# Early query and key placings behind the first expert rows, and the softmax multiply one unit later

**Profile.** How to read it: one execution, slowest core, us unless ns; L and a number is a source line. 1 busy time by engine, 2 the same in 40 slices (tenths; PEclk the granted TensorE clock), 3 DMA queues, 4 the chain that set the end, 5 groups by cost and what they waited for, 6 DMA issues and landing times.

```text
span 233.4 us, 4951 instructions
## 1 busy us (share of the span) xinstructions
PE 185.2 (79%) x1744; PEld 116.0 (50%) x1744; DVE 145.5 (62%) x335; ACT 112.7 (48%) x227; POOL 108.9 (47%) x192
## 2 busy tenths in 40 slices
PE   0399469939298899888888899989796989987852
PEld 0287134313097789776776344435353535443532
DVE  2953886977627524545465777878686868770254
ACT  2330315234067656444545568665657383858340
POOL 6000337771609950000000576686757567678750
PEclk9999999985579999999999999999999999998598
DMA  6997931156657994111010520101102011111111
GB/s 191 315 233 188 348 146 45 49 130 195 191 182 183 248 240 109 45 48 34 22 27 25 152 68 20 32 25 26 52 18 61 6 41 38 42 39 40 52 44 45
DMA packets 23472, 23.31 MB, mean 100 GB/s; under 512 B 4724, under 2 KB 17396, under 8 KB 23444
## 3 DMA queue, kind: packets, MB, share of 16 engines
q1 hardware_dynamic: 19304, 16.82, 25.0%
q0 software_dynamic: 3088, 5.65, 9.7%
q10 hardware_dynamic: 1056, 0.52, 0.8%
HBM read 11.21 MB, written 5.23 MB: 70 GB/s over the span
## 4 chain that ended last, share of the span: by engine, by line
PE 34%; DVE 19%; DMA 17%; POOL 11%; ACT 7%; issue 6%; SPq 4%; DVEq 1%; POOLq 0%
PE bank L1097 10%; PE wide L1087 9%; DMA rot<-inv_dram 7%; POOL xs_dram L443 7%; DVE mx L778 5%; SPq L367 4%; POOL probs_all L464 4%; DMA inv_dram<-inv 3%; PE bank L903 3%; ACT probs_all L623 3%; PE bank L1053 3%; ACT xnT L571 2%; PE bank L961 2%; DMA xs_dram<-xn,slot 2%; DMA xs<-xs_dram 2%
## 5 line engine op out<-in xcount | busy, mean ns | idle before, releaser
L464 POOL TENSOR_SCALAR_AFFINE_SELECT probs_all<-probs_all 128x512 f32<-128x512 f32 x64 | 40.0, 650 | 71.5 <-ACT probs_all L623 71.0
L623 ACT ACTIVATE probs_all<-wide 128x1536 f32<-128x1536 f32 x32 | 46.4, 1450 | 37.4 <-PE wide L993 37.2
L778 DVE TENSOR_REDUCE mx<-bank 128x2 f32<-128x512 f32 x64 | 41.1, 684 | 7.8 <-PE bank L972 7.6
L571 ACT ACTIVATE xnT<-wide,w 128x128 f32<-128x128 f32 x92 | 26.2, 368 | 16.1 <-PE wide L1087 16.1
L1053 PE MATMUL bank<-probs_all,v_all_pads 128*32 128x128 f32 (+1 forms) x512 | 28.8, 344 | 5.5 <-POOL probs_all L464 5.3
L961 PE MATMUL bank<-causal_neg,ident_b 128*128 128x256 bf16 (+1 forms) x96 | 24.7, 312 | 7.4 <-DVE mx L778 5.9
L1097 PE MATMUL bank<-w,xnT 128*128 x184 | 25.8, 283 | 4.6 <-ACT xnT L571 3.1
L1087 PE MATMUL wide<-xsT,w 128*128 128x128 f32 x184 | 26.1, 287 | 1.3 <-DVE w L804 1.3
L1097 PEld LDWEIGHTS bank<-w,xnT 128*128 128x128 f32 x184 | 22.3, 191 | 7.4 <-issue 7.4
L1087 PEld LDWEIGHTS wide<-xsT,w 128*128 128x128 f32 x184 | 23.9, 203 | 1.9 <-DVE w L804 1.8
L798 DVE TENSOR_TENSOR xnT<-bank,w 128x128 f32<-128x128 f32 x23 | 6.7, 291 | 25.1 <-PE bank L1097 25.1
(11 more groups left out here) (139 smaller groups left out, 278.0 us busy)
## 6 DMA issues: line engine op xcount, KB each, us to landing
stk<-part_early SPq DMA_DIRECT2D x24, 128.0 KB
stk<-probs_all POOLq DMA_DIRECT2D x24, 128.0 KB, 4.9
w_all<-in_W1b SPq DMA_DIRECT2D x2, 1288.0 KB, 8.7
ys_dram<-xnT SPq DMA_DIRECT2D x11, 128.0 KB, 1.9
xs_dram<-probs_all SPq DMA_DIRECT2D x5, 256.0 KB, 7.1
xs<-xs_dram SPq DMA_DIRECT2D x8, 128.0 KB, 4.2
out_rows<-low SPq DMA_DIRECT2D x8, 128.0 KB, 1.9
rot<-inv_dram SPq DMA_DIRECT2D x28, 32.0 KB
```

The lines of the kernel that those rows point to most:

```text
L464: pool.affine_select(out=rows, in_=rows, compare_op=ALU.is_ge, fill=0.0, base=0, pattern=[[0, G], [1, P]], channel_multiplier=-1).then_inc ...
L571: ins = nc.scalar.activation(hidT[t % 2][:, c * P:(c + 1) * P], p_pre[t % 2][:, c * P:(c + 1) * P], ACT.Gelu, bias=w1[t % 3][:, F + c:F + ...
L623: nc.scalar.activation(probs[s % 2], p_st[:, :], ACT.Exp, scale=float(HD) ** -0.5).then_inc(exp_done, 1)
L778: v.tensor_reduce(mx[:, pp, 1, c, uu, :], bk.rearrange("p (a n) -> p a n", n=S), AX.X, ALU.max).then_inc(sm_read, 1)
```

**Timings so far.**

| what | value |
|---|---|
| median of 3 runs | 238.2 us (235.33 to 238.41) |
| the profiled execution's own time | 235.15 us |
| its span in the trace | 233.4 us |
| PE busy | 185.2 us, 79% |
| DVE busy | 145.5 us, 62% |
| ACT busy | 112.7 us, 48% |
| POOL busy | 108.9 us, 47% |
| mean granted TensorE clock | 0.944 |
| `xs<-xs_dram` from SyncE, issue to landing | 4.2 us (median of 8) |

**Task.**

```python
xn = _layernorm(x, axis=-1)
x = x + attn_ref(xn, ...) + ffn_ref(xn, ...)
# attn_ref: q = xn @ W_q; lat = layernorm(xn @ W_dkv); k, v = lat @ W_uk, lat @ W_uv; rope on q and k
scores = jnp.where(causal, jnp.einsum('bhqd,bhkd->bhqk', q, k) / jnp.sqrt(jnp.float32(HEAD_DIM)), -jnp.inf)
out = jnp.einsum('bhqk,bhkd->bhqd', jax.nn.softmax(scores, axis=-1), v)
# out.reshape(b, t, D_MODEL) @ W_o
# ffn_ref: idx = argmax(xn @ Wr + br), gate = its softmax probability
# y = gelu(xn @ W1[idx] + b1[idx]) @ W2[idx] + b2[idx], times the gate
```

**Change tried.** SyncE waits, before its 24 placings, until the load of the first two slots has landed. In VectorE's attention loop the multiply by the inverse sums of a sequence moves from the first to the second unit of a group of four.

```diff
@@ -326,6 +326,7 @@
                 sp.wait_ge(y_copied, 2 * i + k)
                 sp.dma_start(slot_rows(ys_dram, i, k), y_sb[i % 3][:, 0:k, :]).then_inc(y_stored[i % 3], 16)
 
+            sp.wait_ge(xs_first[0], 16)
             for n, ready in enumerate((first_part, second_part, third_part)):
                 for q in (1, 0):
                     place_part(sp, q, 0, n, ready)
@@ -870,7 +871,7 @@
                         negate((s + AHEAD) // 2)
                 if g == 2 and n >= 1:
                     invert_sums(n - 1)
-                if g == 0 and n >= 2:
+                if g == 1 and n >= 2:
                     normalise(n - 2)
                 if g == 2 and n >= 2:
                     finish_rows(n - 2)
```

**After the run.** Run time went up by 6.6%.

The kernel became slower: 252.64 us (median of 4 runs, 251.59 to 253.47) against 237.08 us (4 runs). The ratio is 1.0659, with a 95% interval of 1.0561 to 1.0756. The profiled execution took 253.47 us, the longest of the four; its span is 251.7 us (233.4 before) and its mean granted TensorE clock 0.887 (0.944).

What follows compares the result with a forecast made beforehand. It took the expert stage to be bound by two transfers and then SyncE's queue, and attention by VectorE's waits for inverse sums. -4.5 + 2 = -2.5 us against some 238 gave 235.5 us, range 229.5 to 240.5.

Steps and rivals of the forecast that it cites:

- the scatter and the first load would land sooner: Start of expert stage: with SyncE's placings held back both land sooner, gaining at most TensorE's 4.2 us wait.
- SyncE's 24 issues, begun near 59 us, would end at 76 to 79 us: SyncE's queue, expert stage: 24 placings at 0.84 us each; only afterwards can the load of slots 6 and 7 be issued.
- a landing like the 5.01 us of the first load: Expert stage: the load of slots 6 and 7, issued after SyncE's placings, would be there at 81 to 84 us.
- the transpose that needs the load was put near 79.5 us: Expert stage: the transpose needing slots 6 and 7 came just before the expert products that run at 80.92 us.
- about +2 us: Expert stage: the 4.2 us gained are lost again to the later load; this half ends 1 to 4 us behind.
- strongest way to the other side: Expert stage: late placings meet GpSimd's 24, slots 6 to 9 come 8 to 10 us late; about 243.5 us.
- about -4.5 us: Attention: the moved multiply returns TensorE's 5.9 us lost to VectorE, less some that comes back as waits for other engines.
- six with 9.6 us were to go: Attention, VectorE: six of seven waits for inverse sums go almost wholly; the longest, 6.4 us after the loop, stays.

**Why the prediction was wrong.**

It forecast 235.5 us, within 229.5 to 240.5; the time was 252.64 us. The main cause of the loss is one load. The new wait of SyncE put its 24 placings into the same stretch as GpSimd's 24, which they had not met before, and the load of slots 6 and 7 is issued after SyncE's 24 on the same queue. It went out at 78.3 us and landed at 96.7 us, and TensorE stood for 22.7 us before the transpose of slot 6. With this wait alone, and the multiply where it was, the kernel took 258.1 us, so the wait carries the loss.

It takes both parts, the traffic of GpSimd and the place behind SyncE's own placings. With GpSimd's placings held back until this load had landed the stall fell to 6.2 us and the kernel took 237.76 us. With SyncE's 24 placings moved to GpSimd's queue there was no stall and it took 231.03 us; as the two sets then also ran one after the other, this run by itself does not say which of the two helped. The landing times of the kernel before do: this load, behind SyncE's 24 placings with GpSimd's not yet begun, landed in 5.0 us, and the next three, beside GpSimd's 24 with SyncE's done, in 5.2 us (median).

Point by point:

- That the scatter and the first load would land sooner, and that TensorE could gain no more than the 4.2 us it waited for them: nearly right. They landed in 2.37 and 2.58 us instead of 5.22 and 5.01, and the first transpose moved from 63.4 to 58.6 us, 4.8 us, 0.6 more than that.
- That SyncE's 24 issues, begun near 59 us, would end at 76 to 79 us: right. They ran from 57.84 to 78.25 us. (At the 0.84 us each that the prediction read, 24 issues from 59 us end at 79.1 us; the 76 has no row behind it.)
- **The step that failed: the load of slots 6 and 7 was given "a landing like the 5.01 us of the first load".** It took 18.43 us. The 5.01 us were those of a load that GpSimd issued on its own queue, while only SyncE's placings were under way. In the changed kernel GpSimd issued its placings from 65.3 to 79.6 us, and the load stood in SyncE's queue. Between 70 and 76 us GpSimd's queue had 72.8% of the DMA engines and SyncE's 28.0%, so SyncE's queue moved 0.31 MB in 6 us, and some 1.2 of the 3.15 MB of its placings were still waiting when the load was put behind them. The size was right for the old schedule, where this very load landed in 5.0 us behind the same 24 placings; what the prediction left out of its sum was that the delay would make them meet GpSimd's. With GpSimd's placings held back the load again landed in about 5 us.
- A smaller miss: the transpose that needs the load was put near 79.5 us, just before the expert products at 80.92 us. Those are the products of slot 7. The program transposes a slot's rows ahead of the products of the slot before it, and in the trace of before slot 6's are transposed at 75.69 us. The load could be late by 3.8 us less than assumed. Together the half that was to end "about +2 us" behind put the first exponential back by 21.4 us.
- The prediction did name this mechanism, late placings meeting GpSimd's on the same DMA engines, as its strongest way to the other side, but put slots 6 to 9 only 8 to 10 us late by it, and the chance of a kernel slower by over 2% at 0.10. The transpose of slot 6 was 21.1 us late, because its load met the queue's order and the sharing at once.
- The multiply moved one unit later was to give about -4.5 us. Alone it gave 232.05 us, a ratio of 0.9812 or about -4.4 us (-1.8 to -7.2 by the interval). That the two agree so closely is in part luck, as the inner account was less good. Five of VectorE's waits for the inverse sums, of 1.0 to 2.1 us, went, 7.7 us in all, where six with 9.6 us were to go. The long one of 6.42 us was not the one behind the loop, as the prediction had it, but the last inside it, where VectorE had no more reductions to do; it stayed, at 6.14 us. The one behind the loop grew from 1.89 to 4.53 us. The 32 units shrank by 7.2 us in the run with the move alone, more than the 5.9 us that TensorE had waited for VectorE, and 1.9 us came back in the tail.

Where the tail takes it back is seen in the end of the changed kernel's chain of waits (start us, us, what):

```profile
229.69 0.61 ACT latn L604
...
230.95 1.81 DMA den<-latn
...
236.61 4.22 DMA rot<-inv_dram
...
240.86 0.96 DVE rot L855
241.82 1.68 DVE rot L847
```

VectorE multiplies sequence 7 of 8 first and the last one after it. Before, that multiply began 1.8 us after the last exponential (223.60 against 221.8 us); with faster units it begins 4.5 us after it (240.86 against 236.4 us). The way of the sums out to DRAM and back takes 11.2 us from the copy to the multiply (229.69 to 240.86 us), has not become shorter (10.3 us before, 213.32 to 223.60 us), and is now what the last sequence waits for.

The Trainium skill, "DMA: Bandwidth & Descriptors", section "Queues, rings and completion order", says that each DMA engine goes round-robin between the queue rows that have work for it, and takes descriptors of one ring in order. The traces agree as far as they go: both queues move in one stretch, SyncE's at 28.0% beside 72.8% of GpSimd's, and the load with some 1.2 MB of placings ahead of it in its queue landed in 18.43 us, while with those placings on GpSimd's queue the loads on SyncE's landed in 6.7 us (median, 64 to 82 us). The single turns are not seen in these views.

The same page of the Trainium skill, section "Issuing engines are not separate DMA queues", says that issuing DMAs from several engines "will only save the time on the sequencer it takes to initiate the DMA". Here the measurement goes further: with 24 placings issued by GpSimd instead of SyncE the kernel took 231.03 instead of 252.64 us, and TensorE's 22.7 us at the load that had stood behind them went too. The two sets of placings no longer ran at once in that run either, so the order on the queue is not all that it changed.

**What to carry to other kernels.**

Before a batch of transfers is delayed, list what is issued after it on the same queue and when the first consumer of that needs it; then ask which other batch it will now meet. A landing time is only good for the traffic in which it was measured: 5 us became 18 us for a load behind one batch of 24 while another ran. And a gain in a pipelined loop is worth the loop's shortening less what the latency behind the loop, no longer hidden, takes back.

**What the runs showed of the hardware.**

With placings of 128 KB waiting in both queues (70 to 76 us of the changed kernel), GpSimd's software queue took 72.8% of the DMA engines' span and SyncE's hardware queue 28.0%: 0.78 against 0.31 MB. That is not all loss for SyncE's queue, as even with GpSimd's placings held back it had only 47.0% (57.7 to 74.5 us). In bytes, each batch by itself moves at about the same rate: SyncE's 2.63 MB in those 16.8 us, or 0.157 MB a us, and GpSimd's 2.42 MB from 70 to 84 us of the kernel before, or 0.173. Side by side SyncE's queue kept a third of its rate (0.052 MB a us) and GpSimd's three quarters (0.13). Why the loss falls so unevenly is not shown here. After the stall of 22.7 us TensorE resumed with a granted clock of 5 tenths, which is 1.2 of 2.4 GHz, and a group of eight matmuls took 1.92 us instead of 1.06.
